# Twelve halves of key blocks in one turn of the main loop in place of four

### Which function is being tuned?

```python
def _L0_xattn_ref(query, kv_source, w_q, w_k, w_v, w_o):
    ...
    q = (query @ w_q.T).reshape(B, T_q, N_HEADS, HEAD_DIM)
    k = (kv_source @ w_k.T).reshape(B, T_kv, N_HEADS, HEAD_DIM)
    v = (kv_source @ w_v.T).reshape(B, T_kv, N_HEADS, HEAD_DIM)
    scale = HEAD_DIM ** (-0.5)
    attn = jax.nn.softmax(jnp.einsum('bqhd,bkhd->bhqk', q, k) * scale, axis=-1)
    out = jnp.einsum('bhqk,bkhd->bqhd', attn, v).reshape(B, T_q, D_MODEL)
    return out @ w_o.T
...
x = x + _L0_xattn_ref(_layernorm(x, axis=-1), ctx_1024, L0_xattn_w_q, L0_xattn_w_k, L0_xattn_w_v, L0_xattn_w_o)
x = x + _L0_attn_ref(_layernorm(x, axis=-1), ...)
x = x + _L0_ffn_ref(_layernorm(x, axis=-1), ...)
```

### What was edited?

The hardware loop counts turns of twelve halves: 7 turns in place of 21. In each turn the body of four halves is written out three times, and `m` becomes an expression of the loop's register, `3*turn + 2 + j`, with `j` from 0 to 2. The order of the halves, and what each does, stay. The halves that are written out ahead of the loop and behind it stay too. It is so on all five engines, since all go through `halves`.

```diff
     ROUNDS = (2, (HALVES - 3) // 4)
+    TOGETHER = 3
+    assert (ROUNDS[1] - ROUNDS[0]) % TOGETHER == 0
     LAST = HALVES + 2
...
             for h in range(4 * ROUNDS[0]):
                 body(h, h % 4, h // 4)
-            with engine.Fori(*ROUNDS) as m:
-                for r in range(4):
-                    body(4 * m + r, r, m)
+            with engine.Fori(0, (ROUNDS[1] - ROUNDS[0]) // TOGETHER) as turn:
+                for j in range(TOGETHER):
+                    m = TOGETHER * turn + ROUNDS[0] + j
+                    for r in range(4):
+                        body(4 * m + r, r, m)
             for h in range(4 * ROUNDS[1], LAST + 1):
                 body(h, h % 4, h // 4)
```

### Where does the old version spend its time?

The page is one execution under the profiler, slowest core; times in us unless marked ns, Lnnn a source line. Parts: engine busy times, 40 slices in busy tenths (PEclk is TensorE's granted clock), DMA queues, the critical chain, the costliest instruction groups (busy, mean ns, idle before and its releaser), DMA issues.

```text
span 2621.6 us, 56193 instructions
## 1 busy us (share of the span) xinstructions
PE 2496.9 (95%) x16506; PEld 1838.8 (70%) x16506; DVE 1839.3 (70%) x3827; ACT 2033.5 (78%) x4945; POOL 416.1 (16%) x402
## 2 busy tenths in 40 slices
PE   4999999999999999999999999999999999999797
PEld 3677777777777677777777777776777777777574
DVE  5777776677676677676676676676677677776355
ACT  1788888888888788788788788887788888888323
POOL 3111121121121121121121121121121111110000
PEclk8999999999999999999999999999999999999898
DMA  4444434434434434433433433443433443443600
GB/s 137 120 107 122 107 90 118 104 90 117 106 93 111 105 92 113 108 95 108 109 97 104 108 96 107 109 100 102 109 99 103 109 102 102 103 104 79 230 5 9
DMA packets 180732, 270.44 MB, mean 103 GB/s; under 512 B 61152, under 2 KB 94432, under 8 KB 173152
## 3 DMA queue, kind: packets, MB, share of 16 engines
q1 hardware_dynamic: 177408, 266.03, 38.4%
q10 hardware_dynamic: 3168, 2.88, 0.3%
HBM read 104.84 MB, written 9.06 MB: 43 GB/s over the span
## 4 chain that ended last, share of the span: by engine, by line
PE 78%; issue 12%; DVE 3%; ACT 3%; DMA 1%; POOL 1%; SPq 1%; ACTq 0%; DVEq 0%; POOLq 0%
PE ps_proj L1086 18%; PE ps_proj L1118 16%; PE ps_tile L1157 15%; PE ps_out L1204 13%; PE ps_unit L1172 12%; ACT ps_tile L620 2%; DVE block_neg_max L829 1%; POOL ctx_lo L551 1%; PE ps_proj L1255 1%; DVE v_sb L811 1%; ACT probs L611 1%; PE ps_out L1304 1%; PE ps_tile L1255 1%; DMA turned_stats<-stats_t 0%; SPq L463 0%
## 5 line engine op out<-in xcount | busy, mean ns | idle before, releaser
L829 DVE TENSOR_REDUCE block_neg_max<-ps_tile 128x1 f32<-128x512 f32 x1568 | 1080.4, 690 | 648.4 <-PE ps_tile L1157 609.0
L611 ACT ACTIVATE probs<-ps_unit 128x512 f32<-128x512 f32 x1568 | 935.9, 598 | 384.9 <-PE ps_unit L1172 270.5
L620 ACT ACTIVATE ps_tile<-ps_tile,block_neg_max 128x512 f32<-128x512 f32 x1568 | 1037.7, 662 | 72.4 <-DVE block_neg_max L829 64.3
L1157 PE MATMUL ps_tile<-k_stack,q_stack 96*128 96x512 f32 x1568 | 674.5, 430 | 65.2 <-ACT ps_tile L620 55.2
L1172 PEld LDWEIGHTS ps_unit<-q_stack,k_stack 98*128 98x128 f32 x3136 | 597.9, 192 | 125.4 <-ACT probs L611 6.6
L1172 PE MATMUL ps_unit<-q_stack,k_stack 98*128 98x256 f32 x3136 | 635.4, 285 | 2.2 <-ACT probs L611 2.2
L1157 PEld LDWEIGHTS ps_tile<-k_stack,q_stack 96*128 96x128 f32 x1568 | 296.2, 189 | 295.5 <-issue 164.8
L1204 PE MATMUL ps_out<-probs,v_sb 128*32 128x256 f32 x6272 | 428.8, 392 | 0.0
L575 POOL TENSOR_TENSOR o_acc<-o_acc,alpha_cols 128x256 f32<-128x256 f32 x196 | 145.6, 763 | 1572.4 <-DMA alpha_cols<-rows 1572.4
L1086 PE MATMUL ps_proj<-ctx_hi,wk_hi 128*128 128x512 f32 x784 | 311.6, 397 | 12.3 <-POOL ctx_lo L551 12.3
L551 POOL TENSOR_TENSOR ctx_lo<-ctx_raw,ctx_hi 128x512 fp32r<-128x512 f32 x196 | 252.7, 1290 | 437.7 <-DVE ctx_hi L693 427.5
(11 more groups left out here) (185 smaller groups left out, 1614.2 us busy)
## 6 DMA issues: line engine op xcount, KB each, us to landing
k_stack<-k_hi SPq DMA_DIRECT2D x784, 128.0 KB, 2.4
ctx_raw<-in_ctx SPq DMA_DIRECT2D x49, 1024.0 KB, 6.2
k_stack<-k_lo SPq DMA_DIRECT2D x392, 128.0 KB, 2.3
alpha_cols<-rows SPq DMA_DIRECT2D x196, 128.0 KB
weight_raw<-in_w_gate_up SPq DMA_DIRECT2D x22, 256.0 KB, 4.3
turned_stats<-stats_t SPq DMA_DIRECT2D x98, 48.0 KB, 1.5
q_stack<-turned_stats SPq DMA_DIRECT2D x196, 8.0 KB, 2.0
integer_weights<-weight_int ACTq DMA_DIRECT2D x22, 128.0 KB, 3.8
```

The costliest lines, as they stand in the source:

```text
L611: nc.scalar.activation(probs[:, (s // 2) % KT, s % 2, :], ps_unit[:, s % 2, :], ACT.Exp).then_inc(unit_exped, 1)
L620: nc.scalar.activation(ps_tile[:, s % 2, :], ps_tile[:, s % 2, :], ACT.Exp, bias=block_neg_max[:, eta, s:s + 1], accum_out=block_sum[:, et ...
L829: nc.vector.tensor_reduce(block_neg_max[:, (r - 1) % 2, s:s + 1], ps_tile[:, s % 2, :], AX.X, ALU.max, negate=True).then_inc(tile_maxed, 1)
L1157: nc.tensor.matmul(ps_tile[:, s % 2, :], q_stack[0:ROWS, head, P * (s % QT):P * (s % QT + 1)], k_stack[back // 2][0:ROWS, head, :], start= ...
```

### How fast was the old version?

| what | us |
|---|---|
| median of three runs | 2624.09 |
| the three runs | 2624.11, 2624.09, 2620.14 |
| profiled execution, span | 2621.6 |
| TensorE busy in it | 2496.9 (95%) |
| ScalarE busy in it | 2033.5 (78%) |
| VectorE busy in it | 1839.3 (70%) |

### What happened to the run time?

New time over old: 0.9859, so faster.

The kernel took 2585.95 us, the median of four runs (2584.64 to 2588.81), against 2624.1 us before: a ratio of 0.9859, with a 95% interval of 0.9845 to 0.9873. That is 38 us less, where 52 us less were forecast.

What follows compares the result with a forecast made beforehand. TensorE was taken to set the loop's pace, except at turn ends, where ScalarE stops. Removing 14 of 20 jumps at 3.70 us each saves 51.8 us, so 2624.1 - 51.8 = 2572 us, between 2562 and 2590.

Steps and rivals of the forecast that it cites:

- What ended last before: At each turn's end: ScalarE stops without a semaphore, 76.7 us in 19 places, and two PSUM banks limit TensorE's running ahead.
- The price of a jump: At each jump back: 97.57 us per turn less 93.87 us for four halves without a jump, 3.70 us.
- The six jumps that stay I take at the old price: At the loop's remaining six jumps back: each still costs what it did before, 3.70 us.
- The longer body itself should cost nothing: In the loop's longer body: no added cost, as written-out halves behind the loop run at the better pace.
- The rival, a longer expression in every wait: In 1344 loop steps: extra register instructions for waits add 94 us, giving 2666 us; chance of slower 0.05.

### Why was the prediction right in direction and 14 us too low?

**The main cause.** The change took 14 of 20 jumps back, from the end of a turn to the start of the loop, out of the kernel, and that made it faster, 2586.0 us in place of 2624.1: 73.1 us were lost at the jumps before, 36.6 us after, and halves without a jump take 23.52 us in both. With every jump taken out, all engines' 84 halves in one turn, the kernel took 2552.0 us; 72 of its 2624.1 us were the jumps. The forecast of 2572 us was too low because each jump that stayed became dearer.

**What ended last before: right.** It was argued that ScalarE's stop behind its own jump is the price, since TensorE can run ahead by only a step or two. With the long body on ScalarE alone, and the four other engines jumping 20 times as before, the kernel took 2574.7 us: 14 places cost nothing, and the six where ScalarE jumps cost 4.00 us each on the mean, as the same six had before.

**The price of a jump: right.** Read from the start of a DMA once a turn, it was 3.70 us; from the halves themselves it is 3.66 us on the mean of 20. Some luck was in it: both figures that were subtracted came out 0.2 us low, 97.57 against 97.74 us for a turn and 93.87 against 94.08 us for four halves without a jump.

**"The six jumps that stay I take at the old price": wrong.** This is the term that was mis-sized. Six at 3.70 us were 22 us in the sum; they measured 36.6 us, 6.11 us each. Of the difference:

- 9.2 us are TensorE's. In the loop of four halves its branch took 0.21 us; in the loop of twelve it took 4.17 us, and TensorE stood idle 3.57 us at each jump with nothing else to wait for. With TensorE alone put back to four halves, its branch was at 0.21 us again, its queue of instructions brought 30 blocks instead of 149, and the jumps cost 27.4 us; the kernel took 2577.7 us in place of 2586.0, and no run of the one reached the runs of the other.
- 3.4 us more, from 27.4 to 24.0 us, go with the long bodies of VectorE, GpSimd and SyncE, since with ScalarE alone long the six cost 24.0 us. The size is not clear of noise: it is from one execution of each kernel, and their runs overlap (2574.0 to 2583.0 and 2573.6 to 2576.8 us). VectorE's stop is seen: with TensorE short it stood idle 16.0 us in four places before its maxima, waiting for nothing that the profile shows, as it did in no kernel with its short body. That it is VectorE's alone was not tried.
- The rest, 24.0 against 22.2 us, is that the mean of 20 held a cheap first jump (0.96 us), and the six places are not the cheapest.

Two halves more, at the loop's entry and in its last turn, cost 1.1 us more than before. In the profiled executions, from which these shares come, the change gained 35.4 us, 16 us less than the 51.8 us that were forecast; by the medians it gained 38.1 us, 14 us less.

The reading that would have shown it was in the profile before: TensorE closed its turn with a branch of 0.21 us and went on with matmuls at full pace, while ScalarE stood for 3.6 us at the same place. One engine paid for a jump and another did not, though both jumped. What the engine that didn't pay had, its whole turn at hand (30 blocks of instructions in the whole kernel), is what the longer body took away (149 blocks).

The Trainium skill, "Runtime: NRT & Kernel Launch", section "Instruction fetch mechanics", says that TensorE has an instruction memory of 128 KiB and most other engines one of 32 KiB, that it is refilled in blocks of 16 KiB, and that a taken branch whose target isn't in the current window of two pages stops until the target is fetched. For TensorE the trace agrees with the block, 16.4 KB, and with the size: the body of twelve halves, an estimated 279 KB, was fetched in each turn, and the body of four, an estimated 93 KB, was not. With the window of two pages it doesn't agree: 93 KB are more than two blocks, and the short loop's branch still took 0.21 us, so here the measurement decides.

**"The longer body itself should cost nothing": right off the jumps, and wrong at them.** Halves without a jump kept their 23.52 us, and straight code of 84 halves had 2.0 us of excess in all.

**The rival, a longer expression in every wait: wrong.** ScalarE's register instructions for one of its waits, before and after:

```profile
L616 ACTq ALU_OP  x1260: 35/35/44, 213.0 to 2258.5; - x180
```

```profile
L620 ACTq ALU_OP  x1260: 35/35/44, 213.3 to 2222.8; - x180
```

As many, and as long: for this wait the longer expression came out as the same instructions. And in the kernel with every jump taken out, which has no register instructions left for its waits, a half still takes 23.52 us, so they were on no path that sets the time.

### What carries over to other kernels?

Price a hardware loop by the stop behind its jump, engine by engine: look in the trace for idle time that no semaphore ends, right behind the branch, and for the engine whose stop the slowest one feels. Lengthen only the bodies of the engines that stop already; TensorE, whose branch took 0.2 us, had its loop at hand, and the longer body made it an engine that stops, with a branch of 4.17 us. Here the long body on ScalarE alone (2574.7 us) beat the long body on all five engines (2586.0 us), and straight code on all beat both (2552.0 us).

### What did the runs show of the hardware that was not expected?

- TensorE's branch back took 0.21 us with a body of an estimated 93 KB and 4.32 us with one of 279 KB, with nothing changed but TensorE's body.
- VectorE jumps at no price with its body of four halves (with the long body on ScalarE alone, 14 jumps of VectorE cost 0.0 us). With twelve, and TensorE short, it stops for 4.0 us at four of six jumps.
- A stop costs more than its idle time. After 3.46 us of idle time at the second of the six jumps the granted clock of TensorE was at half (windows of the changed kernel: us, busy time of TensorE, weight load, VectorE, ScalarE, GpSimd; PEclk is the granted clock):

```profile
780.00:786.00 6.00, 2.54 (x22) 1.66 (x21) 0.97 (x2) 1.41 (x5) 0.96 (x2) 0.85 0.30 76
786.00:792.00 6.00, 6.00 (x20) 4.85 (x20) 2.84 (x9) 3.46 (x9) 0.46 (x1) 0.59 0.59 211
```

 With it, 20 matmuls fit into the second window's 6 us, in place of 42 to 44 in windows before and after it. Added up from windows of 1 us, a jump after the change has 3.57 us of idle time on the mean and loses 2.3 us to the half clock, of 6.11 us in all; the same six places before had 2.5 and 1.4 us, of 4.00. So the dearer jump is a longer idle time and, nearly as much, a dearer restart. Before, with idle times of 2.3 to 3.0 us at all jumps but the first, the clock fell at 13 of 20 jumps, for 1.7 us each, and not at the others, as two windows of 1 us show, the first behind a jump that cost 2.74 us, the second behind one that cost 4.31 us:

```profile
995.00:996.00 1.00, 1.00 (x10) 0.70 (x12) 0.52 (x2) 1.00 (x3) 0.00 (x0) 1.00 0.00 0
...
1287.00:1288.00 1.00, 1.00 (x4) 0.81 (x3) 0.04 (x1) 1.00 (x4) 0.00 (x0) 0.50 0.00 0
```

 The first ran at 2.4 GHz, the second at 1.2 GHz. The idle time alone does not decide it, since 2.28 us of it stand before a fall at one jump and before none at another; what does was not found.
